# Turning the normalised tokens in two jobs instead of one on a three-bank product ring

### What does this kernel compute?

```python
def _cross_attention(x, enc, pad_mask, ln_w, ln_b, Wq, Wk, Wv, Wo):
    b, Lq, _ = x.shape
    Lk = enc.shape[1]
    dh = D // N_HEADS
    resid = x
    xn = _ln(x, ln_w, ln_b)
    q = (xn @ Wq).reshape(b, Lq, N_HEADS, dh)
    k = (enc @ Wk).reshape(b, Lk, N_HEADS, dh)
    v = (enc @ Wv).reshape(b, Lk, N_HEADS, dh)
    scores = jnp.einsum('bqhd,bkhd->bhqk', q, k) * np.float32(1.0 / np.sqrt(dh))
    scores = jnp.where(pad_mask[:, None, None, :], jnp.float32(-1000000000.0), scores)
    p = jax.nn.softmax(scores, axis=-1)
    ctx = jnp.einsum('bhqk,bkhd->bqhd', p, v).reshape(b, Lq, D)
    return resid + ctx @ Wo
```

### Which lines change?

The job `yT` becomes two, `yT0` and `yT1`, one for each half (128) of the columns. Each has its own bank, is full after two transposes and is emptied by one activation of ScalarE. The queries wait for `yT1`. A turn now has 33 jobs on the ring, and with three banks that changes which earlier job each of the later ones, and the first ones of the next turn, share a bank with.

```diff
-                      19: [("cv10", "act"), ("yT", "act")], LAST: [("cv11", "act"), ("cq", "act")]}
+                      19: [("cv10", "act"), ("yT0", "act"), ("yT1", "act")], LAST: [("cv11", "act"), ("cq", "act")]}
...
                 elif s == 19:
                     context_values(i, 1, 0)
-                    turn_tokens(pe, c, P, i, "yT", xhat, normed.this(1))
+                    for t in range(KT):
+                        for sem, count in P.free(i, f"yT{t}", normed.this(1)):
+                            pe.wait_ge(sem, count)
+                        for j in range(PAIR):
+                            last = pe.transpose(P.bank(f"yT{t}")[:, j * T:(j + 1) * T], xhat[:, j, t * 128:(t + 1) * 128], c.ident[:T, :T])
+                        last.then_inc(P.full.sem, 1)
                 elif s == LAST:
                     context_values(i, 1, 1)
-                    project(pe, P, i, "cq", [columns(V["wq"], t) for t in range(KT)], xT, P.got("yT"))
+                    project(pe, P, i, "cq", [columns(V["wq"], t) for t in range(KT)], xT, P.got("yT1"))
...
                 elif s == 19:
                     context_values(i, 1, 0)
-                    act.wait_ge(P.full.sem, P.count_full(i, "yT"))
                     for t in range(KT):
-                        last = act.activation(xT[:, t, :], P.bank("yT")[:, t * TP:(t + 1) * TP], ACT.Identity, scale=c.column["L3_ca_ln_w"][:, t:t + 1],
-                                              bias=c.column["L3_ca_ln_b"][:, t:t + 1])
-                    last.then_inc(P.emptier("yT").sem, 1)
+                        act.wait_ge(P.full.sem, P.count_full(i, f"yT{t}"))
+                        act.activation(xT[:, t, :], P.bank(f"yT{t}")[:, 0:TP], ACT.Identity, scale=c.column["L3_ca_ln_w"][:, t:t + 1],
+                                       bias=c.column["L3_ca_ln_b"][:, t:t + 1]).then_inc(P.emptier(f"yT{t}").sem, 1)
```

### Where does the old version spend its time?

How to read it: one execution, slowest core, us unless ns; L and a number is a source line. 1 busy time by engine, 2 the same in 40 slices (tenths; PEclk the granted TensorE clock), 3 DMA queues, 4 the chain that set the end, 5 groups by cost and what they waited for, 6 DMA issues and landing times. The chain is left out here.

```text
span 3711.1 us, 67817 instructions
## 1 busy us (share of the span) xinstructions
PE 3461.5 (93%) x21748; PEld 2540.5 (68%) x21748; DVE 1933.5 (52%) x5863; ACT 1853.4 (50%) x5421; POOL 404.5 (11%) x488
## 2 busy tenths in 40 slices
PE   8999999999988999999979999999999997888888
PEld 6778778778866666666656766667667664555665
DVE  3654644654544444444544544544554545566656
ACT  3543544544445555555545555545545552444444
POOL 2101101101101111111010000000000001112111
PEclk9999999999998999999989999999999997898999
DMA  6000000000004000000010000000000000000000
GB/s 204 4 12 15 4 12 15 4 12 15 4 21 131 14 13 13 13 8 5 13 53 8 9 8 15 9 8 15 8 8 14 9 3 14 22 16 13 13 26 5
DMA packets 58462, 75.11 MB, mean 20 GB/s; under 512 B 6752, under 2 KB 55584, under 8 KB 57024
## 3 DMA queue, kind: packets, MB, share of 16 engines
q1 hardware_dynamic: 58176, 71.45, 6.3%
HBM read 64.04 MB, written 7.40 MB: 19 GB/s over the span
## 5 line engine op out<-in xcount | busy, mean ns | idle before, releaser
L161 PE MATMUL l_bank<-l_xT,weights_of_layers_and 128*128 128x224 f32 x2816 | 622.0, 374 | 18.7 <-ACT l_xT L1137 8.0
L161 PEld LDWEIGHTS l_bank<-l_xT,weights_of_layers_and 128*128 128x128 f32 x2816 | 546.4, 201 | 65.6 <-ACT l_xT L1137 8.7
L387 ACT ACTIVATE l_pT<-l_bank 125x336 f32<-125x336 f32 (+2 forms) x736 | 347.0, 471 | 339.5 <-PE l_bank L319 329.2
L319 PEld LDWEIGHTS l_bank<-identity,l_p 112*125 112x125 f32 (+2 forms) x2336 | 334.8, 178 | 185.6 <-issue 98.1
L319 PE MATMUL l_bank<-identity,l_p 112*125 112x112 f32 (+2 forms) x2336 | 390.1, 279 | 22.8 <-DVE l_p L363 18.5
L404 ACT ACTIVATE l_p<-l_p,l_nm 112x375 f32<-112x375 f32 x384 | 233.4, 608 | 287.2 <-DVE l_nm L438 285.9
L161 PE MATMUL l_bank<-weights_of_layers_and,l_cT 128*125 128x256 f32 (+2 forms) x960 | 303.3, 454 | 11.4 <-DVE l_queries_or_hidden L1839 9.3
L161 PE MATMUL l_bank<-l_cT,weights_of_layers_and 128*128 128x375 f32 x832 | 305.6, 497 | 0.0
L704 POOL TENSOR_TENSOR l_ve<-l_mv,eps 112x2 f32<-112x2 f32 (+1 forms) x89 | 17.3, 195 | 2434.7 <-DVE l_mv L698 2434.7
L363 DVE TENSOR_SCALAR l_p<-l_p,l_rs 112x375 f32<-112x375 f32 (+1 forms) x608 | 256.4, 422 | 21.7
L400 ACT ACTIVATE l_p<-l_p,l_nm 112x112 f32<-112x112 f32 x512 | 192.2, 377 | 150.7 <-DVE l_nm L434 131.9
(11 more groups left out here) (252 smaller groups left out, 5790.3 us busy)
## 6 DMA issues: line engine op xcount, KB each, us to landing
l_cT<-in_ctx_turned SPq DMA_DIRECT2D x32, 375.0 KB, 3.5
l_cx<-in_ctx SPq DMA_DIRECT2D x16, 375.0 KB
context_rows<-in_ctx_reversed SPq DMA_DIRECT2D x16, 375.0 KB
tokens<-x_after_layer SPq DMA_DIRECT2D x25, 224.0 KB, 2.6
x_after_layer<-l_z SPq DMA_DIRECT2D x24, 224.0 KB, 2.4
weights_of_layers_and<-bias_lines_kept SPq DMA_DIRECT2D x1, 2625.0 KB, 16.2
weights_of_layers_and<-in_L_xattn_w_fused SPq DMA_DIRECT2D x1, 2048.0 KB, 10.9
weights_of_layers_and<-in_L_xattn_w_ff SPq DMA_DIRECT2D x1, 2048.0 KB, 12.9
```

Source lines behind the costliest of these rows:

```text
L161: last = pe.matmul(out, left, right, start=(k == 0), stop=(k == len(pairs) - 1))
L319: last = pe.transpose(TR.bank(m)[:ph.keys, g * ph.rows:(g + 1) * ph.rows], p[:ph.rows, m % self.p_slots, g * ph.keys:(g + 1) * ph.keys], i ...
L387: return act.activation(out, src, ACT.Copy)
```

### How fast was the old version?

| | |
|---|---|
| median of three runs | 3705.43 us (3703.78 to 3712.94) |
| the profiled execution, its own time | 3712.93 us |
| its span in the trace | 3711.1 us |
| TensorE matmuls busy | 3461.5 us (93%) |
| VectorE busy | 1933.5 us (52%) |
| ScalarE busy | 1853.4 us (50%) |
| granted TensorE clock, mean | 0.966 |

### What did the forecast say?

It took the TensorE-ScalarE handoff at the fourth layer's turn edges as the limit: 0.60 us saved less 0.24 us lost, net 0.36 us over seven turns, 2.5 us, giving 3703 us, range 3697 to 3711 us (8 in 10).

### What happened to the run time?

Run time stayed within half a per cent, down by 0.21%.

The changed kernel takes 3702.35 us (median of 21 runs, 3696.24 to 3706.03), the kernel before 3711.41 us (21 runs, 3703.78 to 3714.34). The ratio is 0.9979, interval 0.9972 to 0.9986. That is 0.21%, or 7.8 us, where 2.5 us had been forecast.

The account below looks back on a forecast made before the run.

Parts of the forecast that it names:

- The split itself brings nothing: Turned tokens at the turn's edge: ScalarE copies a context value tile until 3604.36, so splitting the halves gains nothing.
- The 0.60 us of the next tokens' transposes leave the path, as they run while ScalarE still copies the queries: Turn's edge: next tokens' turning waits for the last context values instead of the queries, saving about 0.60 us on seven edges.
- The moved context values cost 0.24 us: Before the queries: cv11 takes cv10's bank, starts near 3604.42 instead of 3603.94, and the queries start 0.24 us later.
- 0.36 us a turn, and nothing elsewhere: Net gain at each of seven turn edges, 2.5 us in all; jobs before these keep their banks, so nothing else changes.
- The way to the other side: ScalarE empties cv10's bank much later in most turns, nothing is regained: 3717 us; slower by over 0.3% had chance 0.04.

### Why the range held, and why the gain was three times the forecast

**The main cause.** The edit raises the ring of three banks from 32 to 33 jobs a turn. With 32, the next turn's tokens shared a bank with the cross queries, and TensorE idled 1.48 us until ScalarE had emptied them. With 33 they share it with a context value tile that ScalarE has emptied 1.8 us before they are turned. That shortens the edge of a turn, from the first copy of the queries to the next turn's first products, from 3.78 to 3.04 us, and the granted clock of TensorE behind the edge, which had fallen to 0.72 in two or three of seven turns, stays at 1.00 in all. The larger part of the gain is this clock: filling the idle time with unused products, with the edge as long as before, gave 5.6 us (by its interval 2.2 to 8.9 us) of the 7.8 us. With only the wait put back into the changed kernel the ratio to the kernel before was 0.9996 (interval 0.9987 to 1.0005) instead of 0.9979; with the 33 jobs but both halves in one bank it stayed at 0.9981 (0.9972 to 0.9990). In this kernel a PSUM bank is held from one writer to the next by a semaphore. The Trainium skill, "PSUM — Partial Sum Buffer", section "PSUM bank collisions raise a hardware error", asks for such a guard: "Semaphore-guard PSUM by bank × quadrant (by bank is the simple version)". In this kernel's trace that guard is the wait of 1.48 us, and the number of jobs decides which job stands behind it.

**"The split itself brings nothing": right.** ScalarE copies a context value tile until after both halves are turned (until 3604.36, turned by 3604.11), so it comes late either way. The 33 jobs with both halves in one bank had the same distances, 3.52 us from the turned tokens to the queries' first copy and 3.04 us from there to the next turn's first products.

**"The 0.60 us of the next tokens' transposes leave the path, as they run while ScalarE still copies the queries": right in kind, 0.74 us in size.** ScalarE had also waited 0.77 us, after its last copy of the queries, for the tokens turned behind it. Now they are ready, and it goes on without a gap. From the queries' first copy to the next turn's first products it is 3.04 us instead of 3.78 us.

**"The moved context values cost 0.24 us": wrong, they cost nothing at the queries.** The second part of the context values, `cv11`, does start 0.47 us later behind the turned tokens (0.85 us instead of 0.38 us), since it now takes the bank of the first part, `cv10`. But the queries had to wait for the second copy of the turned tokens anyway (TensorE idled 0.28 us for it), so they start only 0.11 us later, and ScalarE begins to copy them 3.52 us behind the turned tokens in both kernels. A delay was charged in full that ran partly beside another wait. By the forecast's own terms (3604.42 + 1.04 = 3605.46) it would have been 0.20 us.

**"0.36 us a turn, and nothing elsewhere": the sum came out near for the edge, by errors that offset each other, and left the clock out.** Turns at equal mean clock (0.93) shrank by less than the 0.74 us of the edge, by 0.55 us on average. In one such pair of turns, 71.59 us before and 71.28 us after, the 0.74 us are still there 34 us behind the queries' first copy (VectorE begins the same step at 34.75 and 34.01 us), and 0.31 us are left where the context keys end (43.09 and 42.78 us). The granted clock was 0.63 and then 0.94 in two stretches of 4 us there before, and 0.77 and 0.80 after; the low part now falls on the context keys' eight products and no longer on transposes that wait for VectorE. The eight products before and after:

```profile
3647.64 2.69 PE L161 MATMUL l_bank<-l_cT,weights_of_layers_and 128*128 128x375 f32 x8
3563.30 3.98 PE L161 MATMUL l_bank<-l_cT,weights_of_layers_and 128*128 128x375 f32 x8
```

So the edge's gain is worth some 0.3 to 0.55 us a turn, 2.2 to 3.9 us in seven, where 2.5 us were forecast. The traces agree in the sum: the kernel before with its idle time filled, and no turn's edge at a low clock, needs 502.40 us for the seven turns, the changed kernel 498.24 us, 4.2 us less. But 2.4 us of these lie in one turn (72.00 and 69.59 us, mean clock 0.93 and 0.95), so they are not the edge alone.

**What the forecast lacked.** The term that failed is the "nothing elsewhere": TensorE's idle time at the edge also cost clock, and the forecast had no term for it. In the kernel before, the granted clock of the 6 us that begin 3.2 us behind the queries' first copy was 0.72, half speed (1.2 instead of 2.4 GHz) for part of it, in three of seven turns in two traces and in two of seven in a third; the 16 products there took 4.96 us instead of 3.29 us in one turn. In the changed kernel it was 1.00 in all seven. The Trainium skill, "TensorE: Matmul & The Clock Gate", section "What's actually happening", has it that "the default state is throttled, and activity releases the throttle". The runs agree: with three unused products put into the idle time and the edge as long as before, the clock there was 1.00 in all seven turns and the kernel took 3704.6 us against 3712.07 us, ratio 0.9985 (0.9976 to 0.9994), by that ratio 5.6 us less for more work. The changed kernel still idles 1.09 us at the edge, behind the transposes. Whether the shorter gap or the work ahead of it keeps the clock up there was not separated.

In the traces, filling the idle time took 6.9 us off the seven turns of two executions of the kernel before (509.33 and 509.34 us) and 2.9 us off those of the third (505.29 us). With the 4.2 us of the step from there to the changed kernel, the change is worth 7.1 to 11.1 us in the seven turns. Whole spans differ by 4.2 to 11.1 us (3704.8, 3711.1 and 3711.7 us before, 3700.6 us after), because the third execution also had 2.5 us less in the lead-in of the layer, which the change does not touch, and the changed kernel 0.6 us more behind the seven turns. The measured 7.8 us lie between. The granted clock was in every trace, turn by turn, but only its mean of 0.966 was read.

**The way to the other side**, that `cv11` and the queries move back by a whole copy and product, did not come: in the changed kernel `cv11` waited 0.30 us for the emptying of `cv10`, and the queries started 0.11 us later.

That the forecast of 3703 us came within 1 us of 3702.35 us is luck, and so in part is that the range of 3697 to 3711 us held: it started from 3705.43 us, the median of three runs of the kernel before, and with 21 runs that median is 3711.41 us. From there the same forecast would have been 3708.9 us, and its range, moved with it to 3703 to 3717 us, would have missed narrowly. The base that was too low and the gain that was too small made up for each other; the likeliest size, 2.5 us, was a third of the 7.8 us.

### What carries over to other kernels?

On a ring of buffers the number of jobs a turn is a setting of its own: unless it is a multiple of the number of buffers, some jobs at the wrap stand closer behind a slow reader than the ring's depth, and one more job can cure it, as the 33rd did here. Price an idle gap of TensorE on the path by the granted clock of the stretch behind it, in every turn, and not by its length alone; a few unused products in the gap are a cheap way to measure that price. Ahead of charging a delay to a product, see which wait it already runs beside.

### What was not expected of the hardware?

The clock fell behind the same idle time of 1.48 us in some turns and not in others of one execution: in the kernel before in turns 3 and 5 in two traces and in turn 2 in a third, besides the first turn, whose idle time was 2.34 us, in all three. The stretch of the layer ahead of its first turn took 58.6 us at a clock of 0.73 in two of these executions and 56.1 us at 0.78 in the third, with the same program. A stretch of low clock also moves against the work when a turn gets shorter, and its price changes with what it falls on: the same eight products took 2.69 us or 3.98 us. And unused work of 1.30 us a turn in seven turns made the kernel faster, by a ratio of 0.9985.
